# Two batches at once for the turned input and the queries of the third layer, with a new order of all engines

**Trace summary.** The page is one execution under the profiler, slowest core; times in us unless marked ns, Lnnn a source line. Parts: engine busy times, 40 slices in busy tenths (PEclk is TensorE's granted clock), DMA queues, the critical chain, the costliest instruction groups (busy, mean ns, idle before and its releaser), DMA issues.

```text
span 1281.7 us, 42264 instructions
## 1 busy us (share of the span) xinstructions
PE 1214.8 (95%) x18380; PEld 991.5 (77%) x18380; DVE 1037.5 (81%) x1781; ACT 796.0 (62%) x1257; POOL 742.6 (58%) x879
## 2 busy tenths in 40 slices
PE   7999999999999999999999999999999999898897
PEld 6777777777777788888887777777889888766675
DVE  6788898999999988888888988887544445998886
ACT  5667777766676676557667666675333333777574
POOL 5555788856767575355543564353675767355333
PEclk9999999999999999999999999999999999999999
DMA  6301010010010000000000000010000000000101
GB/s 228 120 26 43 18 35 18 20 41 10 26 31 9 3 19 4 2 6 24 3 3 3 10 26 2 23 51 20 9 9 9 26 1 1 10 17 18 67 3 66
DMA packets 16079, 33.90 MB, mean 26 GB/s; under 512 B 2039, under 2 KB 6423, under 8 KB 15895
## 3 DMA queue, kind: packets, MB, share of 16 engines
q1 hardware_dynamic: 15895, 31.21, 7.6%
HBM read 27.01 MB, written 4.19 MB: 24 GB/s over the span
## 4 chain that ended last, share of the span: by engine, by line
PE 55%; DVE 24%; POOL 9%; issue 5%; ACT 4%; DMA 1%; POOLq 0%; SPq 0%; DVEq 0%; ACTq 0%
DVE s_nm L1534 9%; PE ps L1212 7%; PE ps L1227 7%; PE ps L1200 6%; PE ps L1144 6%; PE ps L1181 5%; PE ps L1029 5%; PE ps L1082 4%; PE ps L1041 3%; DVE s_KH L1488 3%; PE ps L1054 3%; DVE s_Os L1541 2%; PE ps L1178 2%; POOL s_xs L1722 2%; DVE s_stt L1581 2%
## 5 line engine op out<-in xcount | busy, mean ns | idle before, releaser
L1534 DVE TENSOR_REDUCE s_nm<-ps 128x8 fp32r<-128x960 f32 (+1 forms) x352 | 398.2, 1161 | 43.7 <-PE ps L1082 25.4
L1378 ACT ACTIVATE s_PU<-ps 120x1024 f32<-120x1024 f32 (+1 forms) x288 | 282.1, 1023 | 116.3 <-PE ps L1159 115.1
L1144 PE MATMUL ps<-s_Qs,s_KH 32*120 32x256 f32 (+2 forms) x4608 | 191.7, 288 | 11.9 <-DVE s_Os L1541 4.2
L1144 PEld LDWEIGHTS ps<-s_Qs,s_KH 32*120 32x120 f32 (+1 forms) x4608 | 154.2, 179 | 41.5 <-issue 17.7
L1730 POOL TENSOR_TENSOR s_Os<-s_Os,s_Rc 128x512 f32<-128x512 f32 x80 | 86.9, 1086 | 169.3 <-DVE s_Rc L1549 163.9
L1181 PE MATMUL ps<-s_PU,s_Vp 120*32 120x256 f32 x2048 | 136.5, 387 | 7.8 <-DVE s_nm L1534 2.9
L1082 PE MATMUL ps<-s_KH,s_Qs 32*128 32x240 f32 x3072 | 128.8, 292 | 11.5 <-DVE s_nm L1534 3.4
L1669 POOL TENSOR_TENSOR s_xs<-s_xs,s_rowv 128x512 f32<-128x512 f32 x96 | 127.6, 1329 | 12.1 <-DMA s_xs<-x_nat 1.0
L1200 PE MATMUL ps<-s_W,s_oT 128*128 128x256 f32 x896 | 126.6, 290 | 7.7 <-POOL s_oT L1690 4.8
L1029 PE MATMUL ps<-s_xT,s_W 128*128 128x256 f32 (+1 forms) x736 | 126.4, 317 | 3.4 <-POOL s_xT L1677 1.8
L1082 PEld LDWEIGHTS ps<-s_KH,s_Qs 32*128 32x128 f32 x3072 | 103.5, 186 | 31.7 <-issue 9.2
(11 more groups left out here) (101 smaller groups left out, 2311.7 us busy)
## 6 DMA issues: line engine op xcount, KB each, us to landing
s_cf<-ctx_t SPq DMA_DIRECT2D x32, 240.0 KB, 2.6
s_ws<-weights SPq DMA_DIRECT2D x28, 256.0 KB, 2.7
s_nt<-x_t SPq DMA_DIRECT2D x16, 256.0 KB, 3.2
s_xs<-x_nat SPq DMA_DIRECT2D x8, 512.0 KB, 6.2
out<-s_xs SPq DMA_DIRECT2D x16, 256.0 KB, 2.7
s_rowv<-rows SPq DMA_DIRECT2D x6, 512.0 KB, 3.8
s_mi<-mask SPq DMA_DIRECT2D x8, 3.8 KB
s_who<-who SPq DMA_DIRECT2D x1, 128.0 KB, 2.8
```

What stands on the lines that cost most here:

```text
L1144: t = e.matmul(banks[j][0:n, wide * x:wide * x + wide], kz[row[j], lk, g, c, k0:k0 + n], q[row[j], lq, g, qs_], start=(x == 0 and y_ == 0) ...
L1378: t = e.activation(P_of(i, k)[0:n, :, :], pair("B", i, k)[0:n, :, :], ACT.Exp, scale=0.25)
L1534: e.tensor_reduce(o, v, AX.X, ALU.max, negate=True).then_inc(sem["max"])
```

**Old kernel.**

| | before |
|---|---|
| time, median of 3 runs | 1284.87 us (1284.42 to 1285.02) |
| the profiled execution's own time | 1283.64 us |
| its span | 1281.7 us |
| TensorE matmul, busy | 1214.8 us (95%), 18380 matmuls |
| VectorE, busy | 1037.5 us (81%), 1781 instructions |
| ScalarE, busy | 796.0 us (62%), 1257 instructions |
| GpSimd, busy | 742.6 us (58%), 879 instructions |

**Task.**

```python
def _mha(q_in, kv_in, wq, bq, wk, bk, wv, bv, causal):
    q = jnp.einsum('btc,hcd->bhtd', q_in, wq) + bq[None, :, None, :]
    k = jnp.einsum('bsc,hcd->bhsd', kv_in, wk) + bk[None, :, None, :]
    v = jnp.einsum('bsc,hcd->bhsd', kv_in, wv) + bv[None, :, None, :]
    scores = jnp.einsum('bhtd,bhsd->bhts', q, k) * q.shape[-1] ** (-0.5)
    if causal:
        scores = jnp.where(mask, scores, -jnp.inf)
    p = jax.nn.softmax(scores, axis=-1)
    o = jnp.einsum('bhts,bhsd->bhtd', p, v)
    return o.transpose(0, 2, 1, 3).reshape(b_, t_, h_ * d_)

# L2: x is (16, 256, 256), x_e is (16, 120, 256)
h = _mha(_ln(x, ln1_g, ln1_b), _ln(x, ln1_g, ln1_b), mq_w, ..., causal=True)      # SELF
x = x + h @ m_proj_w + m_proj_b
h = _mha(_ln(x, ln2_g, ln2_b), x_e, cq_w, ..., causal=False)                      # CROSS
x = x + h @ c_proj_w + c_proj_b
h = jax.nn.relu(_ln(x, ln3_g, ln3_b) @ f_w1 + f_b1) @ f_w2 + f_b2                 # FFN
return x + h
# the layers L0 and L1 come before it, L3 behind it: attention to the same context
```

**Change tried.** The third layer joins TWOS. Its T and Q steps are then run once for two batches and for each half of the features, and its copies of the queries take 512 columns at a time. The tables WANT and AT have new numbers throughout, for all layers; some durations that the planner counts with are changed too, and two dependencies are written for several halves. Nothing else is changed; the arithmetic is the same.

```diff
-TWOS = ("CROSS", "FFN", "L3")
+TWOS = ("SELF", "CROSS", "FFN", "L3")
...
-    ("T", "SELF"): (355.56, 363.25, 398.38, 426.2, 442.79, 464.34, 484.32, 501.39, 522.49, 538.44, 559.54, 575.88, 594.25, 614.45, 632.82, 649.9),
+    ("T", "SELF"): (357.19, 0, 410.6, 0, 446.33, 0, 486.19, 0, 522.48, 0, 569.61, 0, 595.51, 0, 631.31, 0, 359.96, 0, 413.96, 0, 449.49, 0, 488.24, 0, 525.47, 0, 571.65,
...
-    ("Q", "SELF"): (377.79, 393.6, 402.66, 432.48, 447.53, 470.35, 493.52, 505.98, 530.57, 544.45, 570.66, 580.47, 605.05, 618.86, 642.02, 654.49),
+    ("Q", "SELF"): (384.86, 0, 423.81, 0, 463.9, 0, 500.29, 0, 539.88, 0, 574.32, 0, 611.89, 0, 643.95, 0, 392.79, 0, 433.37, 0, 466.78, 0, 506.83, 0, 543.7, 0, 581.05, 0,
...
-LAND = 1.8
-MOVED = dict(xT=.65, cT=.6, mi=.15, ws=.65, row=1.5, x=1.35, msk=.6, cst=.4, mci=.4, out=.65)
+LAND = 1.3
+MOVED = dict(xT=1.0, cT=.95, mi=.3, ws=1.0, row=1.6, x=1.35, msk=.6, cst=.4, mci=.6, out=.65)
...
-                add("POOL", "bo", after=[("T", pair, 0), ("row", nr, 0)])
+                add("POOL", "bo", after=[("T", pair, f) for f in parts] + [("row", nr, 0)])
...
-                add("DVE", "Kl", after=[("Kh", i, 0)])
+                add("DVE", "Kl", long=2.0 if layer == "L1" else None, after=[("Kh", i, 0)])
...
-            add("POOL" if layer in SPLIT else "DVE", "OTl", long=1.4 if layer in SPLIT else None, after=[("OTh", i, 0)])
+            add("POOL" if layer in SPLIT else "DVE", "OTl", long=1.4 if layer in SPLIT else .92 if layer == "L1" else None, after=[("OTh", i, 0)])
...
-        p.stages["Qh", i, 0].after.append(("cst", 0, 0))
+        p.stages["Qh", even(i), 0].after.append(("cst", 0, 0))
...
-                    w.wait_ge(sem["T"], nth("T", even(i)))
+                    w.wait_ge(sem["T"], max(nth("T", even(i), f) for f in halves(i)))
```

More of the change, by code:

```diff
@@ L27 @@
 WANT = {
[114 rows of a table removed]
-    ("max", "SELF"): (403.15, 421.17, 435.67, 458.31, 477.81, 493.82, 514.87, 532, 550.79, 570.31, 589.6, 605.35, 626.32, 642.55, 660.82, 684.21, 404.28, 423.62, 436.8,
[5 rows of a table removed]
-    ("mTe", "SELF"): (415.56, 434.42, 452.35, 472.5, 489.63, 508.62, 526.69, 546.6, 563.74, 582.61, 601.21, 621, 638.14, 656.63, 677.2, 697.11),
[6 rows of a table removed]
-    ("exp", "SELF"): (416.99, 438.79, 455.56, 474.84, 491.98, 510.99, 533.2, 548.95, 566.08, 586.38, 602.6, 623.35, 639.57, 658.07, 678.63, 699.46, 417.9, 439.7, 456.47,
[4 rows of a table removed]
-    ("cap", "SELF"): (424.74, 444.55, 466.94, 480.47, 493.06, 519, 539.66, 557.16, 568.44, 587.46, 615.45, 629.18, 647.83, 662.57, 682.58, 703.97, 425.5, 447.27, 461.22,
[8 rows of a table removed]
@@ L169 @@
-    ("rec", "SELF"): (439.47, 457.87, 476.13, 493.38, 516, 533.13, 553.05, 571.44, 589.35, 606.48, 624.64, 646.23, 664.79, 679.72, 700.85, 716.62),
-    ("nmul", "SELF"): (445.31, 458.27, 477.52, 493.82, 516.4, 533.53, 553.45, 571.84, 591.72, 606.88, 625.04, 646.63, 665.19, 681.38, 701.25, 718.97),
-    ("turn", "SELF"): (446.48, 460.57, 483.24, 497.73, 519.16, 534.79, 557.34, 574.51, 593.64, 608.63, 629.01, 647.8, 666.36, 683.53, 706.92, 720.79),
-    ("OTh", "SELF"): (447.36, 462.35, 484.07, 502.8, 520.98, 538.27, 558.17, 575.71, 595.46, 610.22, 629.84, 650.64, 668.22, 684.36, 707.75, 721.62),
@@ L173 @@
-    ("OTl", "SELF"): (450.35, 463.74, 484.76, 503.75, 521.67, 538.96, 558.86, 578.14, 596.15, 613.37, 631.95, 656.24, 672.98, 685.34, 712.27, 722.31),
[29 rows of a table removed]
-    ("max", "CROSS"): (704.79, 708.71, 728.56, 737.29, 744.77, 763.27, 774.3, 783.94, 800.06, 808.24, 820.94, 832.93, 854.02, 857.91, 868.55, 884.67, 705.86, 707.64,
-        727.49, 739.01, 743.7, 761.59, 773.24, 785, 798.41, 809.92, 822, 831.87, 852.3, 858.98, 871.36, 887.14, 711.2, 717.53, 733.86, 748.78, 753.98, 767.47, 781.08,
-        787.39, 806.62, 812.92, 828.78, 841.1, 856.85, 863.34, 881.72, 889.34, 710.14, 715.56, 731.19, 747.71, 752.92, 769.15, 780.02, 786.33, 805.56, 811.85, 826.48,
-        842.17, 855.08, 864.41, 878.78, 890.4),
@@ L207 @@
-    ("M", "CROSS"): (714.16, 725.1, 736.99, 751.26, 755.2, 775.26, 786.03, 791.19, 810.45, 819.12, 834.52, 844.12, 858.78, 866.89, 883.14, 892),
-    ("mTe", "CROSS"): (714.68, 726.63, 739.04, 752.48, 755.92, 775.78, 786.74, 792.93, 810.98, 820.5, 835.04, 844.94, 859.3, 868.11, 883.66, 893.23),
[4 rows of a table removed]
-    ("exp", "CROSS"): (718.6, 729.74, 741.22, 756.19, 765.9, 778.57, 791.5, 803.5, 814.32, 824.85, 836.48, 846.08, 863.26, 870.1, 887.88, 904.08, 719.51, 728.83, 742.13,
[7 rows of a table removed]
-    ("rec", "CROSS"): (730.67, 750.48, 756.13, 775.37, 786.07, 792.26, 807.69, 818.62, 826.23, 840.3, 850.72, 871.11, 885.74, 899.39, 913.26, 929.73),
@@ L222 @@
-    ("nmul", "CROSS"): (731.07, 750.88, 756.63, 775.77, 787.84, 792.66, 808.09, 822.86, 826.63, 840.91, 853.94, 872.22, 886.14, 899.79, 917.52, 936.97),
-    ("turn", "CROSS"): (732.25, 752.18, 760.91, 777.13, 790.33, 797.73, 813.98, 825.55, 834, 843.98, 866.73, 876.79, 888.21, 904.93, 925.73, 942.46),
-    ("OTh", "CROSS"): (735.75, 753.01, 761.74, 782.25, 792.41, 799.11, 820.77, 826.38, 837.39, 851.85, 868.38, 878.39, 895.14, 906.78, 926.56, 946.17),
-    ("OTl", "CROSS"): (737.19, 755.23, 762.43, 782.94, 793.86, 799.81, 821.46, 827.83, 838.08, 852.54, 869.07, 879.08, 895.83, 907.47, 928.87, 949.69),
[88 rows of a table removed]
[120 rows of a table added]
@@ new lines @@
+    ("max", "SELF"): (407.06, 422.3, 441.05, 459, 481.27, 499.05, 517.55, 533.62, 552.51, 568.33, 592.28, 610.49, 627.98, 642.67, 667.14, 685.8, 405.93, 423.43, 442.18,
[5 rows of a table added]
+    ("mTe", "SELF"): (416.62, 435.37, 453.69, 472.75, 489.42, 509.19, 528.05, 545.7, 564.14, 583.4, 601.27, 622.13, 638.04, 658.28, 677.05, 698.61),
[6 rows of a table added]
+    ("exp", "SELF"): (417.6, 438.24, 455.12, 475.72, 491.15, 511.7, 530.4, 548.56, 566.49, 587.55, 604.18, 624.48, 640.83, 661.7, 679.73, 700.96, 418.51, 439.15, 456.03,
[4 rows of a table added]
+    ("cap", "SELF"): (419.35, 443.8, 463.96, 476.8, 504.45, 513.56, 531.48, 551.31, 567.57, 588.63, 609.82, 625.56, 651.69, 670.47, 685.11, 706.22, 421.46, 448.34, 461.75,
[8 rows of a table added]
@@ new lines @@
+    ("rec", "SELF"): (439.2, 460.13, 475.57, 493.06, 511.94, 533.37, 549.93, 570.59, 590.66, 604.8, 626.31, 645.73, 672.26, 683.49, 703.84, 716.87),
+    ("nmul", "SELF"): (444.56, 460.53, 477.56, 493.46, 512.34, 538.44, 552.07, 572.32, 594.21, 606.39, 628.53, 646.13, 674.55, 683.89, 704.24, 717.27),
+    ("turn", "SELF"): (445.75, 463.3, 490.92, 497.77, 520.74, 539.63, 555.21, 573.84, 596.8, 617.5, 630.24, 654.28, 675.97, 688.9, 705.43, 719.25),
+    ("OTh", "SELF"): (447.54, 464.13, 493.95, 498.91, 521.57, 544.08, 559.57, 577.42, 600.11, 620.09, 631.07, 655.11, 678.3, 689.73, 707.17, 720.25),
@@ new lines @@
+    ("OTl", "SELF"): (448.49, 465.11, 494.91, 501.31, 522.55, 544.83, 560.26, 582.37, 600.8, 622.98, 644.93, 663.03, 682.69, 691.67, 708.42, 721.83),
[29 rows of a table added]
+    ("max", "CROSS"): (707.35, 715.04, 728.98, 738.92, 752.52, 763.94, 774.49, 785.82, 799.36, 808.94, 824.14, 833.56, 851.06, 858.26, 874.1, 887.34, 706.29, 710.41,
+        730.04, 737.86, 747.43, 762.87, 775.55, 788.25, 801.11, 810, 821.23, 834.62, 852.13, 859.32, 873.04, 888.41, 712.91, 718.19, 732.68, 749.56, 754.91, 767.27, 781,
+        789.32, 805.86, 816.29, 826.68, 842.51, 857.11, 862.97, 881.3, 889.63, 713.97, 717.12, 736.54, 748.49, 755.98, 769.02, 782.31, 790.38, 804.79, 815.22, 827.74,
+        841.45, 855.43, 860.66, 880.23, 890.7),
@@ new lines @@
+    ("M", "CROSS"): (716.53, 723.55, 738.57, 753.1, 759.93, 772.09, 785.52, 792.03, 807.54, 819.63, 834.86, 844.03, 859.26, 864.86, 883.36, 891.91),
+    ("mTe", "CROSS"): (717.24, 726.9, 739.57, 753.83, 760.68, 773.74, 786.47, 793.24, 809.14, 820.51, 835.52, 844.64, 859.79, 866.1, 883.89, 892.98),
[4 rows of a table added]
+    ("exp", "CROSS"): (721.37, 730.32, 744.95, 757.95, 766.45, 779.43, 793.51, 802.17, 811.98, 825.11, 836.83, 847.9, 864.61, 870.12, 887.57, 905.53, 722.28, 731.23,
[7 rows of a table added]
+    ("rec", "CROSS"): (737.61, 747.15, 762.13, 772.3, 782.06, 797.49, 812.67, 822.29, 823.31, 843.58, 853.19, 875.17, 879.98, 886.89, 907.65, 929.39),
@@ new lines @@
+    ("nmul", "CROSS"): (738.01, 747.79, 762.53, 774.13, 782.46, 797.89, 813.07, 824.07, 826.66, 843.98, 853.59, 876.86, 885.02, 887.69, 917.63, 944.99),
+    ("turn", "CROSS"): (739.99, 750.62, 768.34, 779.04, 791.45, 800.43, 814.26, 825.8, 839.72, 850.06, 864.03, 878.05, 886.21, 906.97, 925.46, 946.18),
+    ("OTh", "CROSS"): (741, 751.45, 770.24, 783.36, 794.42, 803.08, 819.08, 826.63, 840.55, 855.01, 871.03, 878.91, 889.39, 919.08, 934.1, 947.01),
+    ("OTl", "CROSS"): (741.69, 752.18, 770.93, 784.05, 795.11, 803.77, 819.77, 831.48, 841.24, 857.69, 871.72, 879.6, 899.02, 921.75, 939.3, 947.7),
[88 rows of a table added]
@@ L314 @@
     ("cst", "L0"): (2.35, 0, 0, 0, 0, 0, 0, 0, 0, 0, 0, 0, 0, 0, 0, 0),
[1 row of a table removed]
[1 row of a table added]
 }
 AT = {
```

(12 more changed lines are left out.)

**Estimate beforehand.** TensorE was taken to bound the kernel where the change acts, busy 279.7 of 290.0 us. The sum was about 1284.9 - 0.2 (halved matmuls) - 0.5 (copies) - 1 (order) = 1283.2 us, range 1279 to 1287.5 us.

**Outcome.** The kernel needs nearly the same time, 0.28% less.

The changed kernel takes 1281.17 us (median of 6 runs, 1279.26 to 1283.37) against 1284.92 us before (6 runs beside it, 1284.42 to 1285.03): a ratio of 0.9972, 95% interval 0.9959 to 0.9985. So it is faster, by 3.75 us in the first timing and by 2.8 us in the second.

A forecast was written before the change was run, and what follows sets the result against it.

The forecast's parts named there:

- Half the query matmuls: Third layer, TensorE: two groups of 12 matmuls become two of 6, same columns; eight pairs give 0 to 0.5 us.
- The shorter copies of the queries: Third layer: 512-wide copies save ScalarE about 4 us in all, VectorE something alike, both off the path; credited 0.5 us.
- The new order: Whole span: new order of all engines takes a little of TensorE's 67 us idle time; credited 1 us.
- The strongest rival: Third layer: first batches wait, two banks held, TensorE runs dry; 0.3 us a pair, 1.5 at start, 1288 us; slower: 0.21.

The follow-up runs named there:

- the second: The changed kernel timed again, unchanged, against the kernel before: 1281.81 us against 1284.61, ratio 0.9975 (0.9962 to 0.9988).
- one run here: Kernel before, unpaired, with 626 wanted times of the changed kernel, seam at the last F2 matmul, where the orders differ: 1285.78 us, ratio 1.0007.

**Why the prediction came near in time and missed where it comes from.**

The main cause of the measured 0.9972 is the new order of the engines in the last layer, behind the last feed-forward matmul, and not the pairing in the third layer. With the old beginning, unpaired, and exactly the new order from 1036 us on, the kernel took 0.9978 of the time before (0.9968 to 0.9987), at no higher mean clock (0.9929 against 0.9934); the whole change, timed beside it, took 0.9975. With the pairing and the new beginning but the old order of the end it took 1.0002 (0.9994 to 1.0011). That shows the pairing and the new order of the beginning to be worth nothing together; the two were not taken apart.

*Half the query matmuls would be worth 0 to 0.5 us.* This held: their busy time fell from 126.4 to 125.9 us over the kernel, and a group takes 1.50 us from start to start instead of 1.53. With the same columns the time stays nearly the same, whatever the number of instructions.

*The shorter copies of the queries were credited 0.5 us.* About 4 us less were reckoned for ScalarE and something alike for VectorE; the copies came down by 2.7 us (62.1 to 59.4) and 1.9 us (64.2 to 62.3). Of the 0.5 us nothing arrived: between 360 and 650 us TensorE's idle time went up from 10.3 to 11.4 us. The waits from which the credit was read name VectorE's maxima and GpSimd's causal mask, and not these copies. Neither VectorE nor ScalarE sets TensorE's pace there by its sum (254.8 and 187.0 us busy of 290); TensorE waits for single pieces, and this relief did not reach it. The last feed-forward matmul came at 1095.1, 1095.1, 1096.5 and 1097.3 us in four profiled executions with the old beginning and at 1096.4, 1097.4 and 1098.3 us in three with the new one, so the beginning gained nothing, and may have lost about a microsecond.

*The new order was credited 1 us, because "the start and the end, where it idles most, keep their work".* This is the step that failed. The end does keep its work, 2680 matmuls to the last; but how long TensorE idles in it depends on the order of all engines, and that was new. From the last feed-forward matmul to the last matmul TensorE took 182.3 us in the paired kernel with the old end and 177.6 us in the unpaired kernel with the new end, each with one stretch at 1.2 GHz ahead of its last microseconds; 3.6 of these 4.7 us are idle time of TensorE, and the other 1.1 us were not traced to a cause. The lead arises in 800 matmuls that both run at full clock, in 55.6 and 49.5 us, with 6.4 and 1.6 us of idle time; 1.5 us of it are lost again behind them. Behind the last matmul another 1.9 us are given back: the new end issues ten of its stores back to back from 1269.45 us on, the DMA engines are busy without a gap until about 1277.3 us, and the span ends 5.5 us after the last matmul, where it ended 3.6 us after it. That leaves 4.7 - 1.9 = 2.8 us, as much as the timed ratio of the new end alone gives (0.22% of 1284.6 us). The order was worth nearly three times its credit, and all of it lies where the prediction had written it off.

What the new order does better there is seen but not taken apart. In the old one VectorE's low parts of the keys took 3.0 to 3.3 us at three places, with GpSimd working beside them, and TensorE then stood 1.79 us waiting for the queries' low parts; in the new one they take 1.30 us at the matching place, and TensorE goes through. The Trainium skill, page "SBUF — State Buffer", section "SBUF: two separate sides", says that a VectorE operation with two inputs in SBUF and a GpSimd operation that reads SBUF hold a shared pair of ports in turn, each for its whole length. The traces agree: a pair that started beside a GpSimd addition of 1.28 us took 2.39 us, against 1.30 us alone. But giving GpSimd alone nearly its new turns, which shortened these pieces, made the kernel slower, 1.0026 (1.0015 to 1.0036): GpSimd then let a context buffer go 10 us later, and ScalarE waited 4.9 us for the load into it. So removing the contention is not by itself worth anything here, and which engine's turns matter most stays open.

*The strongest rival was that a pair's first batch waits for both inputs, 0.3 us a pair and 1.5 us at the start, ending at 1288 us.* Its direction is seen, not its size: in the stretch that holds most of the third layer TensorE idled 10.2 to 10.6 us in five profiled executions without the pairing and 11.4 to 12.0 us in three with it. What of this is the waiting for both inputs was not taken apart.

The sum was 1283.2 us; the kernel took 1281.17. With nothing for the copies and 2.8 us for the order it would have been 1281.9 us, and 0.7 us remain. Some of that may be granted clock: in the runs of either kernel the time falls by about 0.6 us for each 0.001 of mean granted clock (a straight line through the runs), and the changed kernel's mean was 0.9935 over 15 runs against 0.9927 over 60, which makes about 0.5 us. That the time lay near the sum is in part luck: of the 3.75 us gained the sum had 1.7, half a microsecond of it for copies that brought nothing. The two profiled executions differ in clock by more than the medians, with two stretches at 1.2 GHz in the end of the old one. With matmuls that nobody reads in the gaps ahead of them, 2.8 us came back. A reader of these two traces alone, whose ends differ by 6.8 us, would put nearly half of that down to the clock, where the mean clocks of all runs give about 0.5 us.

**What to carry to other kernels.**

When a diff carries a new schedule for the whole program beside a local change, price the two apart, and price the schedule by the idle time of the bounding engine in every stretch, the unchanged ones too: equal work does not mean equal waits. Exchanging the halves of two schedules at a point where they agree tells which of them pays, while a seam where they don't can cost as much as the gain: 4.3 us in one run here, which hid the answer. A shorter stretch ahead of the last stores is worth only what the stores leave of it: 1.9 of 4.7 us were lost behind the last matmul here.

**What the runs showed of the hardware that was not expected.**

Short idle gaps of TensorE were dear. Gaps of 1.8 us ahead of 1181.6 us and of 0.4 and 0.7 us ahead of 1211.7 us in the kernel before were each followed by a stretch at 1.2 GHz, and with matmuls that nobody reads in the gaps the clock stayed at 2.4 GHz there and 1.2 and 1.6 us came back; over all timed executions the mean granted clock was 0.9957 with them and 0.9925 without. Which gaps are followed by such a stretch differs from one execution to the next: the changed kernel, profiled twice, had one at 17.6 us the first time and one at 412.4 us the second. The times of the kernel before went from 1282.3 us at a mean granted clock of 0.995 to 1287.3 us at 0.989.

A pair of VectorE pieces with two inputs in SBUF (the low parts of the keys) that took 1.30 us alone took up to 3.30 us where GpSimd worked beside it, and GpSimd's own addition went from 1.28 to 1.58 us.
